# Path weights scaled by factor rows on VectorE, a new ending, and 64 unused bytes in the memory map

**Profile.** One profiled execution on the slowest core, in us unless ns is written; L12 is line 12 of the kernel. 1 busy time (PEld: TensorE's weight loads), 2 busy tenths in 40 slices (PEclk: granted clock), 3 DMA queues, 4 the chain that ended last, 5 costly groups with the idle time before them and its releaser, 6 DMA issues.

```text
span 423.4 us, 5242 instructions
## 1 busy us (share of the span) xinstructions
PE 413.1 (98%) x1864; PEld 339.5 (80%) x1864; DVE 288.6 (68%) x422; ACT 249.0 (59%) x405; POOL 76.9 (18%) x131
## 2 busy tenths in 40 slices
PE   8999999999999999999999999999999999999992
PEld 7888887888888887778888788888878888877881
DVE  5776896685389768683748746566847376478865
ACT  6736553596894777665836447664644866444421
POOL 3260000030012230000026040004431002710121
PEclk9999999999999999999999999999999999999997
DMA  7773566484356222000001410000140001101002
GB/s 264 275 297 103 185 238 194 151 284 164 99 168 205 100 101 100 0 2 0 2 26 50 177 73 0 2 0 26 54 144 2 1 1 19 81 2 50 25 27 99
DMA packets 12846, 40.12 MB, mean 95 GB/s; under 512 B 2322, under 2 KB 2322, under 8 KB 11796
## 3 DMA queue, kind: packets, MB, share of 16 engines
q1 hardware_dynamic: 12820, 39.78, 27.2%
HBM read 34.53 MB, written 5.24 MB: 94 GB/s over the span
## 4 chain that ended last, share of the span: by engine, by line
PE 91%; DVE 4%; ACT 2%; issue 2%; POOL 1%; DVEq 0%; POOLq 0%
PE bank L1450 36%; PE bank L1298 25%; PE bank L1377 19%; PE bank L1345 2%; PE bank L1381 2%; PE bank L1285 1%; DVE work L1066 1%; PE bank L1307 1%; PE bank L1357 1%; PE bank L1472 1%; PE bank L1319 1%; PE bank L1405 1%; PE bank L1469 1%; DVE raw L1161 0%; ACT h_h L756 0%
## 5 line engine op out<-in xcount | busy, mean ns | idle before, releaser
L1377 PE MATMUL bank<-x_h,mb_h 128*128 128x512 f32 x128 | 50.3, 393 | 0.0
L1450 PE MATMUL bank<-h_h,stage_h 128*128 128x512 f32 x128 | 50.2, 392 | 0.0
L1377 PE MATMUL bank<-x_l,mb_h 128*128 128x512 f32 x128 | 49.9, 389 | 0.0
L1377 PE MATMUL bank<-x_h,mb_l 128*128 128x512 f32 x128 | 49.8, 389 | 0.0
L1450 PE MATMUL bank<-h_h,stage_l 128*128 128x512 f32 x128 | 49.8, 389 | 0.0
L1450 PE MATMUL bank<-h_l,stage_h 128*128 128x512 f32 x128 | 49.8, 389 | 0.0
L509 POOL TENSOR_TENSOR corr<-var,newton_a 128x2 f32<-128x2 f32 (+2 forms) x12 | 8.0, 669 | 140.3 <-DVE var L1136 139.6
L1377 PEld LDWEIGHTS bank<-x_h,mb_h 128*128 128x128 f32 x128 | 24.0, 188 | 5.4 <-issue 0.2
L1377 PEld LDWEIGHTS bank<-x_h,mb_l 128*128 128x128 f32 x128 | 24.0, 188 | 5.2 <-issue 0.2
L1450 PEld LDWEIGHTS bank<-h_h,stage_h 128*128 128x128 f32 x128 | 24.0, 188 | 5.2 <-issue 0.2
L1450 PEld LDWEIGHTS bank<-h_l,stage_h 128*128 128x128 f32 x128 | 24.0, 188 | 5.2 <-issue 0.2
(11 more groups left out here) (241 smaller groups left out, 1075.9 us busy)
## 6 DMA issues: line engine op xcount, KB each, us to landing
raw<-in_ent SPq DMA_DIRECT2D x24, 512.0 KB, 4.3
work<-in_ent SPq DMA_DIRECT2D x8, 512.0 KB, 4.4
raw<-in_path SPq DMA_DIRECT2D x6, 512.0 KB, 4.0
raw<-in_xr SPq DMA_DIRECT2D x3, 1024.0 KB, 4.8
out<-raw SPq DMA_DIRECT2D x12, 256.0 KB, 2.5
fold<-in_ap SPq DMA_DIRECT2D x8, 256.0 KB, 5.2
amp<-in_xt SPq DMA_DIRECT2D x2, 1024.0 KB, 5.2
path_t<-in_xt SPq DMA_DIRECT2D x2, 1024.0 KB, 5.8
```

The lines of the kernel that those rows point to most:

```text
L1377: nc.tensor.matmul(dst, a[:, k, c], v[:, k, :], start=k == 0 and n == 0, stop=False)
L1450: last = nc.tensor.matmul(dst, a, v, start=k == 0 and p == 0, stop=k == KT - 1 and p == 2)
```

**Timings so far.**

- time, median of three: 426.24 us (426.0 to 426.33)
- profiled execution: 425.3 us, span 423.4 us
- granted TensorE clock, mean: 0.994
- busy in the span: PE 413.1, DVE 288.6, ACT 249.0, POOL 76.9 us
- busy from 89 to 153 us: PE 64.0, DVE 46.1, ACT 45.3 us
- busy from 124 to 153 us: PE 29.0, DVE 25.2 us
- chain that ended last: PE 91%, DVE 4%, ACT 2%, issue 2%

**Reference program.**

```python
def _L0_ffn_ref(x, ...):            # x is already x @ W.T + adapter
    amp = jax.nn.sigmoid(x @ amp_w + amp_b)
    ph = jnp.tanh(x @ ph_w + ph_b) * math.pi
    h = (jnp.cos(ph) + jnp.sin(ph)) * amp
    for l in range(L):               # L = 2
        e = h @ ent_w[l] + ent_b[l]              # 512 -> 2048
        ent = e @ ent_pw[l] + ent_pb[l]          # 2048 -> 512
        h = _layer_norm(h + ent, ln3_g[l], ln3_b[l])
        t = jnp.einsum('bsd,pdf->pbsf', h, path_w[l]) + path_b[l][:, None, None, :]
        mod = jnp.cos(phase[l]) + jnp.sin(phase[l])
        interf = jnp.sum(t * mod[:, None, None, :], axis=0)
        h = _layer_norm(h + interf, ln4_g[l], ln4_b[l])
    return h
x = x + _L0_ffn_ref(_L0_cond_ref(x, ...), ...)
```

**Modification.** The path tiles are now loaded untransposed. The factors are turned once by TensorE, written to DRAM, read back as rows on all partitions, and VectorE multiplies, adds and puts in the identity. The path transposes are gone. The fold's identity matmuls and the spread of the last bias row use F32R (the row is split in two). The warm-up multiplies ones that VectorE sets, nine times instead of eleven. In the last batch, the last tile is computed and squared in two halves of 256 columns, two tiles are finished by ScalarE and GpSimd, and two by VectorE. A tensor of 64 bytes per partition that nobody uses lies between the features (x, h, z) and the weights (mb, stage).

```diff
+        ident_r = sb("ident_r", [P, P], F32R)
...
         z_l = sb("z_l", [P, KT, T], F32R)
+        apart = sb("apart", [P, 16])
...
+        half_sum, half_eps = sumsq[:, 0:1], sumsq[:, 1:2]
+        mod_t = mod[0:2 * L * KT, 0, 0:P]
+        mod_row = fold[:, 0:L, :]
...
+        row_h, row_l = h_h[:, 2, :], h_l[:, 2, :]
...
-        SPREAD_STEP = {11: 0, 12: 1}
+        SPREAD_STEP = {13: 0, 14: 1}
...
-        WARM = 11
+        WARM = 9
...
-                return bank[6 + k % 2][:, :]
+                return path_t[:, k, :]
...
-            return bank[KT + n] if n < 2 else bank[NORM_BANK]
+            return bank[KT + 2 + n] if n < 2 else bank[2 if n == 2 else NORM_BANK]
...
-        OUT_LAST = (0, 1, 3, 2)
+        POOL_OUT, DVE_OUT = (0, 1), (3, 2)
+        HALVES = (slice(0, D // 2), slice(D // 2, D))
...
+                if g == FT - 2:
+
+                    sp.wait_ge(mod_turned, 1)
+                    sp.dma_start(mod_pool, mod_t).then_inc(rows_out, 16)
+                if g == FT:
+
+                    sp.wait_ge(llo, KT)
+                    sp.wait_ge(rows_out, 16)
+                    sp.dma_start(mod_row, mod_pool.rearrange("(l c) p -> l (c p)", l=L).partition_broadcast(P)).then_inc(
+                        rows_in, 16)
...
-                    sp.wait_ge(path_mm, 2 * KT)
+                    sp.wait_ge(stage_done, 3 * KT)
...
-            own.inc(nc.gpsimd.memset(ones[:, :], 1.0), pool)
+            pool.wait_ge(ones_set, 1)
...
+            nc.gpsimd.tensor_tensor(ident_r[:, :], ident[:, :], ident[:, :], ALU.mult).then_inc(const_done, 1)
...
-            for l in range(L):
-                for j in range(KT):
-                    pool.wait_ge(path_mixed, l * KT + j + 1)
-                    diagonal = path_t[:, j, j * P:(j + 1) * P]
-                    nc.gpsimd.tensor_tensor(diagonal, diagonal, ident[:, :], ALU.add).then_inc(path_ready, 1)
...
+                if not with_next:
+                    for n, i in enumerate(POOL_OUT):
+                        pool.wait_ge(scaled, n + 1)
+                        nc.gpsimd.tensor_tensor(res_tile(b, i), res_tile(b, i), turn[i], ALU.add).then_inc(pool_out, 1)
...
-            def path_scale(l, j):
-
-                g = at["P", l, j]
-                act.wait_ge(mod_done, 1)
-                act.wait_ge(raw_in[g % RING], raw_value(g))
-                first = raw_slot[g % RING][:, 0:D]
-                nc.scalar.activation(first, first, ACT.Copy,
-                                     scale=trig_col[:, 0, 2 * l * KT + j:2 * l * KT + j + 1]).then_inc(path_scaled, 1)
-
...
+            def mod_turn():
+
+                act.wait_ge(mod_mm, 1)
+                nc.scalar.activation(mod_t, bank[1][0:2 * L * KT, 0:P], ACT.Copy).then_inc(mod_turned, 1)
...
+            def root_last(b, i, count, eps):
+
+                c = slice(3 * NT + i, 3 * NT + i + count)
+                act.wait_ge(sq_done, sq_at[b, i + count - 1])
+                nc.scalar.activation(root[:, c], sumsq[:, c], ACT.Abs_reciprocal_sqrt,
+                                     bias=eps[:, 0:1]).then_inc(rooted, 1)
+
+            def scale_out(i):
 
                 n = 3 * NT + i
-                act.wait_ge(sq_done, sq_at[b, i])
-                nc.scalar.activation(root[:, n:n + 1], sumsq[:, n:n + 1], ACT.Abs_reciprocal_sqrt,
-                                     bias=eps_sum[:, 0:1]).then_inc(rooted, 1)
+                act.wait_ge(pair_set, 1)
+                act.wait_ge(gained, (B - 1) * NT + i + 1)
+                nc.scalar.activation(turn[i], turn[i], ACT.Copy, scale=rstd[:, n:n + 1]).then_inc(scaled, 1)
+
+            def half_square(h):
+
+                n = 3 * NT + NT - 1
+                c = HALVES[h]
+                if h == 0:
+                    act.wait_ge(half_out, 1)
+                else:
+                    act.wait_ge(v_done, v_at[B - 1, STAGES - 1, NT - 1])
+                nc.scalar.activation(path_t[:, NT - 1, c], work[:, NT - 1, c], ACT.Square,
+                                     accum_out=sumsq[:, n:n + 1] if h else half_sum[:, :]).then_inc(
+                    sq_done if h else half_squared, 1)
 
...
+                    token_square(b, 0)
+                    token_square(b, 1)
+                    root_last(b, 0, 2, eps_sum)
+                    scale_out(0)
+                    token_square(b, 2)
+                    root_last(b, 2, 1, eps_sum)
+                    half_square(0)
+                    scale_out(1)
+                    half_square(1)
+                    act.wait_ge(half_set, 1)
+                    root_last(b, 3, 1, half_eps)
...
+            nc.vector.memset(ones[:, :], 1.0).then_inc(ones_set, 1)
...
             def path_mix(l, j):
 
                 g = at["P", l, j]
-                c = (2 * l + 1) * KT + j
                 slot = raw_slot[g % RING]
-                dve.wait_ge(path_scaled, l * KT + j + 1)
-                if j == 0:
-                    if l:
-                        dve.wait_ge(path_mm, KT)
-                nc.vector.scalar_tensor_tensor(path_t[:, j, :], slot[:, D:2 * D], trig_col[:, 0, c:c + 1],
-                                               slot[:, 0:D], ALU.mult, ALU.add).then_inc(path_mixed, 1)
+                diagonal = path_t[:, j, j * P:(j + 1) * P]
+                dve.wait_ge(raw_in[g % RING], raw_value(g))
+                dve.wait_ge(rows_in, 16)
+                own.inc(nc.vector.tensor_tensor(slot, slot, mod_row[:, l, :], ALU.mult), dve)
+                if l:
+                    dve.wait_ge(stage_done, KT + j + 1)
+                own.inc(nc.vector.tensor_tensor(path_t[:, j, :], slot[:, 0:D], slot[:, D:2 * D], ALU.add), dve)
+                nc.vector.tensor_tensor(diagonal, diagonal, ident[:, :], ALU.add).then_inc(path_mixed, 1)
 
...
+                if st == STAGES - 1:
+                    dve.wait_ge(y_mm, y_at[0, 0, NT - 1])
+                    own.inc(nc.vector.tensor_scalar(row_h, bias[:, st, :], negmean[:, c], None, ALU.add), dve)
+                    nc.vector.scalar_tensor_tensor(row_l, bias[:, st, :], negmean[:, c], row_h.bitcast(F32),
+                                                   ALU.add, ALU.subtract).then_inc(bias_done, 1)
+                    return
...
+            def scale_pair():
+
+                c = slice(3 * NT, 3 * NT + 2)
+                dve.wait_ge(rooted, 2)
+                newton(c, sumsq[:, c], D * EPS, pair_set)
+
+            def token_half(h):
+
+                n, c = 3 * NT + NT - 1, HALVES[h]
+                if h == 0:
+                    dve.wait_ge(half_mm, 1)
+                else:
+                    dve.wait_ge(y_mm, y_at[B - 1, STAGES - 1, NT - 1])
+                dve.wait_ge(squared, (B - 1) * 12 + 2 * KT + NT)
+                dve.wait_ge(zlo, (B - 1) * 12 + 2 * KT + NT)
+                source = bank[0] if h == 0 else bank[Y_BANK + NT - 1]
+                nc.vector.scalar_tensor_tensor(work[:, NT - 1, c], source[:, HALVES[0]], rstd[:, n - NT:n - NT + 1],
+                                               bias[:, STAGES - 1, c], ALU.mult, ALU.add).then_inc(
+                    v_done if h else half_out, 1)
+
+            def gain_half(h):
+
+                c = HALVES[h]
+                if h == 0:
+                    dve.wait_ge(half_out, 1)
+                    dve.wait_ge(out_done, (B - 2) * NT + NT)
+                else:
+                    dve.wait_ge(v_done, v_at[B - 1, STAGES - 1, NT - 1])
+                nc.vector.tensor_tensor(turn[NT - 1][:, c], work[:, NT - 1, c], gb[:, 0, c], ALU.mult).then_inc(gained, 1)
+
+            def half_add():
+
+                dve.wait_ge(half_squared, 1)
+                nc.vector.tensor_scalar(half_eps[:, :], half_sum[:, :], D * EPS, None, ALU.add).then_inc(half_set, 1)
+
             def scale_last(b, i):
 
                 n = (STAGES - 1) * NT + i
-                dve.wait_ge(rooted, i)
-                newton(slice(n, n + 1), sumsq[:, n:n + 1], D * EPS)
+                dve.wait_ge(rooted, i + 1)
+                dve.wait_ge(half_set, 1)
+                newton(slice(n, n + 1), sumsq[:, n:n + 1], D * EPS if i < NT - 1 else half_eps[:, :])
 
             def finish_last(b, i):
 
                 n = (STAGES - 1) * NT + i
-                dve.wait_ge(gained, b * NT + i + 1)
+                dve.wait_ge(gained, b * NT + i + 1 + i // (NT - 1))
                 dve.wait_ge(res_done, b * NT + i + 1)
-                if i < 2:
-                    dve.wait_ge(r_done, r_at[b, i])
...
-                    for i in range(NT):
+                    for i in range(NT - 1):
                         token_out(b, i)
                         if i == 0:
                             gain_out(b - 1, 3)
                             finish_out(b - 1, 3)
                         gain_last(b, i)
-                        if i == 2:
-                            finish_last(b, 0)
-                            scale_last(b, 2)
-                    finish_last(b, 1)
+                        if i == 1:
```

(168 more changed lines are left out.)

**Forecast.** TensorE, busy 413.1 of 423.4 us, was taken to bound the kernel; 4.8 - 0.15 + 1.3 + 0.5 + 0.5 + 1.5 - 0.3, about 8 us saved, less 1 us for VectorE, gave 418.8 us, range 408 to 422.

**Outcome.** Change in run time: +0.53%.

The changed kernel takes 428.32 us (median of 5 runs, 427.84 to 428.54) against 426.0 us before on the same chip: ratio 1.0053, 95% interval 1.0040 to 1.0066. It is slower by 2.3 us; the forecast was 418.8 us.

The account below looks back on a forecast made before the run.

Parts of the forecast that it names:

- 64 unused bytes: Padding between features and weights: expected to give nothing; if reads collided, removing that would give about 403 us, one chance in seven.
- The path tiles' transposes: 32 fp32 transposes of the path tiles leave TensorE's queue: 4.8 us saved, against about 0.15 for the new one.
- The fold's identity matmuls: Identity matmuls had 3.1 us on TensorE; F32R should save 1.3.
- The spread of the last bias row: Two fp32 passes of 0.59 us become two F32R matmuls at a step of 0.23 us, saving about 0.5.
- The front: Warm-up at the start, earlier and shorter: could give 1.2 us, counted as 0.5 because first operands must be there.
- The ending: After VectorE's last finishes at 420.17 us: two finishes moved away and the last tile squared in halves, 1.5 us less.
- half-width matmuls: Last tile computed in halves at the end: 0.3 us more charged.
- VectorE's load: Path tiles' product, sums and diagonals: some 9 us more VectorE work in a 64 us stretch, charged at 1 us.
- the strongest case that the prediction named against itself: VectorE falls behind in the second path-tile group, factor rows' DRAM way holds up the ring: over 9 us stalls, about 428.

**Why the prediction was wrong.**

The main cause of the measured outcome is the 64 unused bytes. With them taken out of the changed kernel it took 421.8 us instead of 428.3; put alone into the kernel before they took it from 425.5 to 432.3 us. So the change is a gain of about 4 us, which the prediction had put at 8 (less 1 us charged for VectorE), and a loss of about 6.5 us, which it had put at nothing.

**The path tiles' transposes: 4.8 us, less 0.15 for the new one, were counted, about 3.4 came.** Busy time of a group includes the tail of its last record, which the next matmul overlaps: four transposes are busy for 0.60 us, but they start every 0.108 us, and 32 times that is 3.5 us. The starts agree. The first stage starts at 153.07 us before and at 148.87 in the changed kernel without the bytes. Of these 4.20 us about 0.8 belong to the identity matmuls; the other 3.4 are what 32 transposes had cost, less the one that was added.

**The fold's identity matmuls: 1.3 us were counted, about 0.8 came.** One identity and three products took 0.92 us from start to start before. In F32R they take 0.80 to 0.82 us, once 0.90, over eight of them.

**The spread of the last bias row: 0.5 us of gain were counted, 0.5 of loss came.** By the prediction's own figures, two passes of 0.59 us less two of 0.23, the gain should have been put at 0.7. The two fp32 passes had taken about 0.9 us in the slices behind the second stage. The two F32R ones now stand between the first norm and the second stage, where TensorE waits 0.6 us for VectorE's split of the row: from the start of the first stage to that of the second it is 21.19 us (148.87 to 170.06) instead of 19.80 (153.07 to 172.87).

**The front: 0.5 us were counted, none came.** The warm-up is shorter and starts at 1.05 us instead of 1.52, and the steady stream starts at 8.48 us instead of 8.50. I had named the arrival of the first operands as a limit and had still counted half.

**The ending: 1.5 us less were counted, 0.4 more came.** GpSimd's two adds of 1.3 us hold VectorE up: a product of 0.69 us took 1.69, a step of 0.16 us took 1.24. With both adds left out (and with them the last sum of two tiles) the tail behind TensorE's last matmul fell from 8.5 to 6.8 us, that is 1.3 below the 8.1 of before: most of what I had counted is there, and the adds beside VectorE take it back. By the Trainium skill, "SBUF — State Buffer", section "Who interferes with whom", a VectorE instruction with two SBUF inputs contends with a GpSimd instruction that reads SBUF. The trace agrees: both delayed instructions have two such inputs, and took 1.69 us for 0.69 and 1.24 for 0.16. The half-width matmuls cost 2.8 us for the tile (0.118 us each) instead of 2.7; that is 0.1 more, and 0.3 had been charged.

**VectorE's load: 1 us was charged, nothing came.** VectorE was to fall behind, at a price of 1 us, or of over 9 us, and so about 428 us, in the strongest case that the prediction named against itself. For each path tile it now has 1.22, 0.69 and 0.29 us of work instead of 0.75, 11.6 us more in all, and it is busy for 48.9 of the 57 us from 93 to 150. TensorE has no wait in that stretch. That a time near 428 us was named for this case is chance.

**Together.** 3.4 and 0.8 us of gain, less 0.5 for the row, 0.4 for the ending and 0.1 for the half-width matmuls, are 3.2 us. The span without the bytes is 420.2 us for 423.4 of before, which is the same 3.2. So the parts account for the gain, and the 6.5 us of the bytes for the sign. The prediction's own terms, 8.15 us of gain less 1 us charged, lead from 426.2 to 419.1 us and not to 418.8, which changes nothing in this.

**What to carry to other kernels.**

In streams of F32R matmuls like these, keep the distance between moving operands and weights a multiple of 256 bytes, and add up the sizes whenever a small tensor is put between large ones: 64 bytes cost 6.5 us over some 1,180 matmuls of 512 columns. When a change bundles something that touches every matmul with many small savings, price its loss as well as its gain, and ask whether the trace before holds a case of it at all. Take the price of a short TensorE group from start to start, not from its busy time, and do not hand GpSimd work that reads SBUF beside VectorE's last chain.

**What the runs showed of the hardware.**

- The step of F32R matmuls of 128x512 depends on the distance between moving operand and weights: 226.9 ns at multiples of 256 bytes, 233.3 (features moving) and 229.2 (weights moving) at 64 more, 232.8 and 232.4 at 128 more. In the second role the moving operand lies above the loaded one, in the first below. Counted with its sign, a gap of 64 bytes leaves 192 by 256 in the first role and 64 in the second, while 128 leaves 128 in both, and there both roles cost alike; that this explains the difference between the roles is not shown. A gap of 192 bytes was not tried, and whether bf16 matmuls feel it is open.
- The 24 matmuls of 256 columns with weights moving, at the end, did not feel the gap: their step was 117.9 ns with 64 bytes, 118.4 with 128 and 119.7 without.
- Beside a GpSimd add of 1.3 us even a VectorE instruction of one column per partition took 1.24 us instead of 0.16.
